# A triangular inverse in a decoder kernel: quadrant products replaced by block-diagonal 128x128 stationaries

## The diff under test

The masked Gram matrix is cut once more, by a mask of the diagonal blocks, into `Mx` (128 x 16 x 128, block diagonal). It is the stationary side of X at all levels; the level mask is applied by VectorE as X leaves PSUM, where ScalarE only copied. For Y the stationary side is `TTf`, the block-diagonal spread of the transposed inverse, which ScalarE (three blocks) and VectorE (one) now refresh after every level; its last refresh is needed only in the last substitution round. A product of half a group is 8 matmuls with 128x128 stationaries and 32 moving columns in place of 32 quadrant matmuls. Four convolution matmuls go ahead of the levels, the rest into levels 1 to 3. The exponential of the next group goes after level 2, and the convolution and `g` products use other banks, so that the wait for SiLU stands after the `g` products.

```diff
+        Mx = sb("Mx", [P, NT * NH, P], life=first)
         Bc = sb("Bc", [P, NT * NH, BLK], life=first)
-        Cl = sb("Cl", [P, LEVELS - 1, NT * NH, BLK], life=first)
         y2 = sb("y2", [P, NT, P], life=first)
-        c_in = Cl[:, :, :, :].rearrange("p l m c -> p (l m c)").rearrange("p (n c) -> p n c", c=P)
+        c_in = Mx
...
-        conv_bank = lambda t: (bkA[:, 0, :], bkA[:, 1, :], bkB[:, 1, 0, :], bkB[:, 1, 1, :])[t]
+        conv_bank = lambda t: (bkB[:, 1, 0, :], bkB[:, 1, 1, :], bkA[:, 0, :], bkA[:, 1, :])[t]
         turn_to = lambda t: (bkA[:, 0, :], bkA[:, 1, :], bkC[:, :], bkD[:, :])[t]
         gram_bank = lambda t, h: (bkA[:, 0, :], bkA[:, 1, :], bkC[:, :], bkD[:, :])[h] if t >= 2 else bkB[:, h // 2, h % 2, :]
+        g_bank = lambda t: (bkB[:, 0, 0, :], bkC[:, :], bkD[:, :], bkB[:, 0, 1, :])[t]
...
-                    pe.wait_ge(*at("D.trA", Now(g - 1), 2))
-                    pe.wait_ge(*at("D.trD", Now(g - 1), 2))
-                    pe.wait_ge(*at("D.msk", Now(g - 1), 5))
+                    pe.wait_ge(*at("D.msk", Now(g - 1), 2))
...
+        def betas_act(act, g):
             i = Now(g)
             act.wait_ge(*at("D.z", i, 1))
             nc.scalar.activation(ez, bkA[:, 0, 3 * P:3 * P + NT * NH], ACT.Exp, scale=-1.0).then_inc(sem("D.ez"), 1)
+
+        def silu_act(act, g):
+            i = Now(g)
             act.wait_ge(*at("D.qkv", i, 1))
             if g:
                 act.wait_ge(sem("v_out"), 16 * g)
                 act.wait_ge(*at("D.vkb", Now(g - 1), 1))
                 act.wait_ge(*at("D.qkn", Now(g - 1), 1))
-            for n, bank in enumerate((bkA[:, :, :], bkB[:, 1, :, :])):
+            for n, bank in ((1, bkA[:, :, :]), (0, bkB[:, 1, :, :])):
                 nc.scalar.activation(qkv[:, 2 * n:2 * n + 2, :], bank[:, :, 0:3 * P], ACT.Silu).then_inc(sem("D.silu"), 1)
...
             def block_products(bank, left, right, done):
-
                 for m in range(NT * NH // 2):
-                    for n in range(NU):
-                        r = quadrant(n)
-                        mm = nc.tensor.matmul(bank[r, m, :], left[r, m, :], right[r, m, :], start=True, stop=True, skip_group_check=True)
-                        if m == NT * NH // 2 - 1:
-                            mm.then_inc(done, 1)
-
-            def between(n):
-                if g + 1 < G:
+                    mm = nc.tensor.matmul(bank[:, m, :], left[:, m, :], right[:, m, :], start=True, stop=True, skip_group_check=True)
+                mm.then_inc(done, 1)
+
+            follows = g + 1 < G
+            if follows:
+                for n in range(4):
                     conv_pe(pe, g + 1, n)
-
             for l in range(1, LEVELS):
                 for a in range(2):
                     if l == 1:
                         pe.wait_ge(*at("D.msk", i, a + 3))
-                    pe.wait_ge(*at("D.cm", i, a + 1 if l == 1 else l + 1))
+                        pe.wait_ge(*at("D.cm", i, a + 1))
                     pe.wait_ge(*at("D.tc", i, 3 * (a + 1) if l == 1 else 2 * l + a + 3))
-                    block_products(X_bank(a), Cl[:, l - 1, half(a), :], Tc[:, half(a), :], sem("D.mmX"))
-                    between(4 * (l - 1) + a)
+                    block_products(X_bank(a), Mx[:, half(a), :], Tc[:, half(a), :], sem("D.mmX"))
+                    if follows and l < TAPS:
+                        conv_pe(pe, g + 1, 4 * l + a)
                 for a in range(2):
-                    if l > 1:
-                        pe.wait_ge(*at("D.tcT", i, 2 * (l - 2) + a + 1))
+                    pe.wait_ge(*at("D.TA", i, 3 * (2 * (l - 1) + a + 1)))
+                    pe.wait_ge(*at("D.TD", i, 2 * (l - 1) + a + 1))
                     pe.wait_ge(*at("D.xs", i, 2 * (l - 1) + a + 1))
-                    block_products(Y_bank(a), TcT[:, half(a), :], Xs[:, half(a), :], sem("D.mmY"))
-                    between(4 * (l - 1) + a + 2)
-            if g + 1 < G:
-                betas_pe(pe, g + 1)
+                    block_products(Y_bank(a), TTf[:, half(a), :], Xs[:, half(a), :], sem("D.mmY"))
+                    if follows and l < TAPS:
+                        conv_pe(pe, g + 1, 4 * l + a + 2)
+                if follows and l == 2:
+                    betas_pe(pe, g + 1)
 
             pe.wait_ge(*at("D.lt", i, 1))
             for t in range(NT):
-                pe.wait_ge(*at("D.expA", i, 4 + 4 * (t // 2 + 1)))
-                pe.wait_ge(*at("D.expD", i, 4 + 4 * (t // 2 + 1)))
-                if t == 2 and g + 1 < G:
-                    pe.wait_ge(*at("D.silu", Now(g + 1), 2))
+                pe.wait_ge(*at("D.expA", i, 4 + 2 * (t // 2 + 1)))
+                pe.wait_ge(*at("D.expD", i, 4 + 2 * (t // 2 + 1)))
                 for h in range(NH):
-                    mm = nc.tensor.matmul(bkB[:, t // 2, t % 2, h * P:(h + 1) * P], Tf[:, t * NH + h, :], LT[:, t * NH + h, :],
+                    mm = nc.tensor.matmul(g_bank(t)[:, h * P:(h + 1) * P], Tf[:, t * NH + h, :], LT[:, t * NH + h, :],
                                           start=True, stop=True)
                 mm.then_inc(sem("D.g"), 1)
 
+            if follows:
+                pe.wait_ge(*at("D.silu", Now(g + 1), 1))
             for n in range(NU):
+                if n == NU - 1:
+                    pe.wait_ge(*at("D.TA", i, 6 * LEVELS))
+                    pe.wait_ge(*at("D.TD", i, 2 * LEVELS))
                 for b in range(GB):
                     if n == 0:
-                        pe.wait_ge(*at("D.expA" if b else "D.expD", i, 14))
+                        pe.wait_ge(*at("D.expA" if b else "D.expD", i, 10))
                     else:
                         pe.wait_ge(*at("D.zz", i, 2 * (n - 1) + b + 1))
                     for t in (2 * b, 2 * b + 1):
...
+            act.wait_ge(s_memset, 14)
+
+            def turned_blocks(a):
+                for n in (0, 1, 2):
+                    r = quadrant(n)
+                    nc.scalar.copy(TTf[r, half(a), r], TcT[r, half(a), :]).then_inc(sem("D.TA"), 1)
+
             for a in range(2):
                 act.wait_ge(*at("D.msk", i, 5 if a else 2))
                 for n in (0, 1):
                     r = quadrant(n)
                     nc.scalar.copy(Bc[r, half(a), :], MT[r, 2 * a:2 * a + 2, :, r].rearrange("p t h c -> p (t h) c")).then_inc(sem("D.expA"), 1)
-            for l in range(1, LEVELS):
+                act.wait_ge(*at("D.tc", i, 3 * a + 2))
+                turned_blocks(a)
+            for l in range(1, LEVELS - 1):
                 for a in range(2):
-                    act.wait_ge(*at("D.mmX", i, NU * (2 * (l - 1) + a + 1)))
-                    nc.scalar.copy(Xs[:, half(a), :], X_bank(a)).then_inc(sem("D.xs"), 1)
-            act.wait_ge(s_memset, 14)
+                    act.wait_ge(*at("D.tcT", i, 2 * (l - 1) + a + 1))
+                    turned_blocks(a)
+                if l == 2 and g + 1 < G:
+                    betas_act(act, g + 1)
             for a in range(2):
-                act.wait_ge(*at("D.tcT", i, 2 * (LEVELS - 2) + a + 1))
-                for src, dst in ((TcT, TTf), (Tc, Tf)):
-                    for n in (0, 1):
-                        r = quadrant(n)
-                        nc.scalar.copy(dst[r, half(a), r], src[r, half(a), :]).then_inc(sem("D.expA"), 1)
+                act.wait_ge(*at("D.tc", i, 2 * (LEVELS - 1) + a + 5))
+                for n in (0, 1):
+                    r = quadrant(n)
+                    nc.scalar.copy(Tf[r, half(a), r], Tc[r, half(a), :]).then_inc(sem("D.expA"), 1)
             if g + 1 < G:
                 silu_act(act, g + 1)
             for t in (2, 3):
                 act.wait_ge(*at("D.g", i, t + 1))
-                nc.scalar.copy(LT[:, t * NH:(t + 1) * NH, :], bkB[:, t // 2, t % 2, :].rearrange("p (h c) -> p h c", h=NH)).then_inc(sem("D.expA"), 1)
+                nc.scalar.copy(LT[:, t * NH:(t + 1) * NH, :], g_bank(t).rearrange("p (h c) -> p h c", h=NH)).then_inc(sem("D.expA"), 1)
+            for a in range(2):
+                act.wait_ge(*at("D.tcT", i, 2 * (LEVELS - 2) + a + 1))
+                turned_blocks(a)
             if g + 1 < G:
                 values_turn_act(act, g + 1)
...
+            m_of = MT[:, :, :, 0:P].rearrange("p t h c -> p (t h) c")
             for a in range(2):
-                pool.wait_ge(*at("D.expA", i, 2 * a + 2))
-                pool.wait_ge(*at("D.expD", i, 2 * a + 2))
-                nc.gpsimd.tensor_tensor(Cl[:, 0, half(a), :], Bc[:, half(a), :], rows_of("level1", NT * NH // 2), ALU.mult).then_inc(sem("D.cm"), 1)
-            for l in range(2, LEVELS):
-                nc.gpsimd.tensor_tensor(Cl[:, l - 1, :, :], Bc[:, :, :], rows_of(f"level{l}", NT * NH), ALU.mult).then_inc(sem("D.cm"), 1)
-            nc.gpsimd.tensor_tensor(LT[:, :, :], MT[:, :, :, 0:P].rearrange("p t h c -> p (t h) c"),
-                                    dw("off").rearrange("p (o c) -> p o c", o=1).to_broadcast([P, NT * NH, P]),
```

(53 more changed lines are left out.)

## What the kernel has to compute

```python
c = 32
q, k = _l2norm(q), _l2norm(k)
v, kb = v * beta[..., None], k * beta[..., None]
attn = -(kb @ k^T) * strict_low                 # per chunk, 32x32
def row_body(i, a):                             # forward substitution
    upd = einsum('...k,...kj->...j', a[..., i, :], a)
    return a.at[..., i, :].add(where(col < i, upd, 0.0))
attn_inv = fori_loop(1, c, row_body, attn) + eye(c)
u, w = attn_inv @ v, attn_inv @ kb
def step(S, xs):
    q_i, k_i, u_i, w_i = xs
    attn_loc = (q_i @ k_i^T) * incl_low
    u_i = u_i - w_i @ S
    return (S + k_i^T @ u_i, q_i @ S + attn_loc @ u_i)
```

## The kernel as it stood

| | |
|---|---|
| median of 3 runs | 1427.43 us (1421.5 to 1430.27) |
| profiled execution | 1422.56 us, span 1420.8 us |
| TensorE matmul busy | 1065.2 us (75%), 12238 instructions |
| TensorE weight load busy | 659.5 us (46%) |
| VectorE, ScalarE busy | 704.7 us (50%), 528.7 us (37%) |
| GpSimd busy | 169.6 us (12%) |
| products of the levels, span 434 to 722 us | 4096 of the matmul instructions |

### Its profile

How to read it: one execution, slowest core, us unless ns; L and a number is a source line. 1 busy time by engine, 2 the same in 40 slices (tenths; PEclk the granted TensorE clock), 3 DMA queues, 4 the chain that set the end, 5 groups by cost and what they waited for, 6 DMA issues and landing times. The chain is left out here.

```text
span 1420.8 us, 28489 instructions
## 1 busy us (share of the span) xinstructions
PE 1065.2 (75%) x12238; PEld 659.5 (46%) x12238; DVE 704.7 (50%) x1683; ACT 528.7 (37%) x806; POOL 169.6 (12%) x134
## 2 busy tenths in 40 slices
PE   4788777776567878978574645553877799999997
PEld 2455554444344766948474313332555543333332
DVE  2366667778664432244432264555567644333343
ACT  1255666665421313113111222322565543333332
POOL 1121111110022121021300112110110000000000
PEclk9999999999878969689677555665899999999999
DMA  5622223330003000000303101701232000000000
GB/s 158 114 67 55 51 66 68 68 68 1 1 1 136 10 16 11 16 3 9 69 2 109 33 30 34 159 1 23 53 67 53 2 0 0 8 0 7 0 8 7
DMA packets 42303, 56.30 MB, mean 40 GB/s; under 512 B 3385, under 2 KB 38970, under 8 KB 39362
## 3 DMA queue, kind: packets, MB, share of 16 engines
q1 hardware_dynamic: 42178, 54.48, 16.6%
HBM read 39.79 MB, written 14.68 MB: 38 GB/s over the span
## 5 line engine op out<-in xcount | busy, mean ns | idle before, releaser
L963 DVE TENSOR_REDUCE mx<-bkA 128x4 f32<-128x512 f32 (+1 forms) x192 | 200.5, 1044 | 123.5 <-PE bkA L892 88.3
L1123 ACT ACTIVATE wide<-bkB 128x1024 f32<-128x1024 f32 x192 | 163.0, 881 | 98.8 <-PE bkB L929 69.5
L2233 ACT ACTIVATE pair<-bkB,MW 128x512 f32<-128x512 f32 x128 | 86.9, 687 | 167.2 <-PE bkB L2119 142.6
L2189 DVE TENSOR_TENSOR pair<-pair,bkA 128x1024 f32<-128x1024 f32 x64 | 77.6, 1220 | 126.7 <-PE bkA L2127 126.7
L2119 PE MATMUL bkB<-XT,MW 128*128 128x512 f32 x256 | 126.7, 617 | 0.0
L2139 PE MATMUL bkC<-pair,MW 128*128 128x512 f32 x256 | 121.4, 597 | 6.2 <-DVE pair L2189 6.2
L2139 PEld LDWEIGHTS bkC<-pair,MW 128*128 128x128 f32 x256 | 46.5, 189 | 64.9 <-issue 44.2
L916 PE MATMUL bkB<-nmT,sel 64*128 64x256 bf16 (+1 forms) x768 | 71.6, 265 | 0.2 <-ACT nmT L1115 0.2
L2119 PEld LDWEIGHTS bkB<-XT,MW 128*128 128x128 f32 x256 | 43.2, 188 | 45.8 <-issue 45.8
L884 PE MATMUL bkA<-ops 48*128 48x256 bf16 (+1 forms) x384 | 38.8, 286 | 33.4 <-DVE mx L963 27.9
L796 PE MATMUL bkD<-W,wide 128*128 128x128 f32 x16 | 4.5, 435 | 74.4 <-DVE wide L1718 74.4
(11 more groups left out here) (366 smaller groups left out, 2057.1 us busy)
## 6 DMA issues: line engine op xcount, KB each, us to landing
stack_scratch<-ups SPq DMA_DIRECT2D x24, 384.0 KB, 2.5
ops<-stack_scratch SPq DMA_DIRECT2D x84, 64.0 KB
pair<-stack_scratch SPq DMA_DIRECT2D x84, 64.0 KB
ops<-in_taps SPq DMA_DIRECT2D x2, 2048.0 KB, 10.7
MW<-in_MW SPq DMA_DIRECT2D x4, 1024.0 KB, 16.7
ops<-stack_scratch SPq DMA_DIRECT2D x12, 192.0 KB
pair<-stack_scratch SPq DMA_DIRECT2D x12, 192.0 KB
W<-in_W SPq DMA_DIRECT2D x1, 2179.0 KB, 8.7
```

The lines of the kernel that those rows point to most:

```text
L963: nc.vector.tensor_reduce(mx[:, b, qt, :, 2 * u:2 * u + 2], bkA[:, :, 0:2 * kw].rearrange("q a (h k) -> q a h k", h=2), AX.X, ALU.max).the ...
L1123: nc.scalar.activation(pT[:, n % 2, kt, :, 0:wd], bkB[:, kt, :, 0:wd], ACT.Exp, scale=SCALE).then_inc(sem("A.exp"), 1)
L2189: nc.vector.tensor_tensor(hT[:, n % 2, :, :], hr[:, n % 2, :, :], bkA[:, n % 2, :].rearrange("p (o t) -> p o t", o=1).to_broadcast([P, HID ...
L2233: nc.scalar.activation(hr[:, n % 2, f, :], bkB[:, n % 2, f, :], ACT.Relu, bias=mw("eb1")[:, 2 * (n % NE) + f:2 * (n % NE) + f + 1]).then_i ...
```

## Measured

Change in run time: +10.0%.

The changed kernel takes 1567.19 us (1564.06 to 1578.98), against 1426.59 us for the kernel before beside it: ratio 1.1003, 95% interval 1.0936 to 1.1071. The prediction was 1443 us. Its profiled execution has a span of 1566.8 us, with 22441 instructions in place of 28489.

A forecast was written before the change was run, and what follows sets the result against it. The prediction took TensorE's half-level products to set the pace where the change acts. Levels +42 us, tail -21 and second-group substitution -5 summed to +16 us, giving 1443 us, range 1427 to 1461.

The forecast's parts named there:

- 16 take about 1.83 us: Level products: with full 128x128 stationaries a half product is 16 loads, about 1.83 us, since 32 take 3.65 us at full clock.
- a loss that a pause had caused: Second group's substitution: 18.8 us at half clock after the pause before it; part may come back, -5 us.
- the strongest way out of the range: Denser TensorE holds full clock through all four substitutions and early levels: another 20 us return, 1423 us, a little faster.
- +42 us on the levels: Levels of all groups: about +10 us in the first, +14 each in the second and third, +4 in the last.
- 1.2 us more for each product: Levels: each half product is 1.2 us longer and on the path; fifteen of sixteen cost 18 us more per group.
- +4 us for the last group: Last group's levels, without convolutions: 31.8 us today at clock 0.51; dense loads need 15 x 1.83 = 27.5 us plus the first.
- the copies and masks fit under the next product: Levels: masking out of PSUM and the copies to block diagonals fit under the next product; no time added for them.
- 21 us back between the last product and the substitution: Tail, last level to substitution: 4 us instead of 9.3, so 5.5 saved three times and 4 in the last group.
- understated gain in the substitution: Second group's substitution, 18.8 us at half clock: part of it may come back, -5 us.

## Looking back

### Why the prediction was wrong

**The main cause is TensorE's clock.** The change turns each product of half a group in a level into 16 weight loads of 128x128, each for 32 moving columns. Under this stream the granted clock stays at 0.50 (1.2 GHz) from the second product to the end of the levels in all four groups, with TensorE busy in 67.10 of 67.10 us in the second group. The second to sixteenth products of the four groups, with the convolutions between them, take 253.0 us in place of 110.8. With the same loads and 128 moving columns in place of 32, the clock had a mean of 0.93 there, they took 142.1 us, and the kernel 1451.3 us in place of 1567.19. That is 116 of the 141 us of slowdown.

**The step that failed: "16 take about 1.83 us".** This is the prediction's price of the 16 weight loads of a product. It took it from a round of the substitution at full clock and used it for all products. Its own rows held the warning: the same 32 loads took 3.65 us in one group and 6.95 us in another. It read that half clock as a loss that a pause had caused, expected a denser TensorE to cure it, and had the opposite sign for the strongest way out of the range: more density, more clock, 1423 us. Measured was 3.41 us a product. A stream of this kind, loads with few columns behind them, did not raise the clock from 0.50, neither with 32 columns nor with 64 (1569.92 us). Nor did it keep it: with 128 columns in level 1 alone, level 2 ran at full clock with 32 columns, levels 3 and 4 fell back, and the kernel took 1513.33 us. No run shows why the narrow stream does this; widths between 64 and 128 columns were not tried.

The Trainium skill, TensorE: Matmul & The Clock Gate, section "Part 1: The HAM clock gate (the "warmup" mystery)", says that the default state is throttled and that activity releases the throttle, by how busy the engine has been. The rise under 128 columns agrees. The 67.10 us at 0.50 with matmul records end to end do not, if busy is read as the busy share of the profile; the measurement decides: busy time alone did not give the clock here.

**Right in kind, too large: the product with full stationaries is longer even at full clock.** At a high clock (128 columns) the fifteen products took 142.1 us against 110.8 before, 31 us more over the four groups. The prediction put +42 us on the levels, 1.2 us more for each product. At full clock a product with its convolution pair took 1.52 us before (532.56 to 534.08 us) and 2.44 us with full stationaries (551.66 to 554.10 us in the run with 128 columns), 0.9 us more. The +4 us for the last group does not follow from the prediction's own figures either: sixteen products at 1.83 us are 29.3 us, less than the 31.8 us it compared them with. Measured in that group at a high clock were 29.3 us for fifteen products against 27.1 before, +2 us. With the products alone put back on quadrants, and everything else as changed, the kernel took 1424.22 us, even with the kernel before.

**Missed: GpSimd beside VectorE.** The prediction said that the copies and masks fit under the next product. The masking out of PSUM does. But GpSimd now starts at once with a mask of 2.45 us and then a subtraction of 4.49 us, and VectorE's copy and level-0 mask, on which the second product waits, grew from 0.60 to 2.65 us and from 0.43 to 4.60 us. From the first product of the levels to the second it went from 18.0 to 40.4 us over the four groups, and the way to the first product from 39.9 to 46.8. With only the subtraction moved behind VectorE's work the mask took 0.43 us again, and first to second product 6.0 us a group in place of 10.1: about 17 of the 22 us are shown to be the subtraction's. That the rest, and the 7 us ahead of the first product, come from the copy beside GpSimd's mask is argued from the rows (2.65 us against 0.60) and was not tried. The Trainium skill, SBUF — State Buffer, section "Who interferes with whom", states that VectorE and GpSimd share a port pair as an exclusive lock, that a Vector instruction with two SBUF inputs contends with a GpSimd instruction that reads SBUF, and that copies can take the pair too. The level-0 mask has two inputs in SBUF and the other is a copy; both rows agree.

**Right: the shorter tail.** The prediction had 21 us back between the last product and the substitution. With the copies for the last round deferred, the exponential taken out and the SiLU wait behind the `g` products, last product to substitution fell from 38.3 to 21.0 us over four groups, 17 us. It is 14.8 us when the `g` products start at a high clock, with 128 columns in the levels. The substitution at half clock in the second group, 28.5 us from its first to its last matmul, became 19.3 us; over the stage that is 9.7 us, where the prediction had 5.

**The sum.** Longer products at a high clock +31, the clock +111, the ways to the first and second product +7 and +22, tail -17, substitution -10: +144 us in the stage. Without the clock term +33 are left, and the kernel with 128 columns, 1451.3 us, lies inside the range of 1427 to 1461 us. That it does is in part luck: the 29 us of the ways to the first and second product were not in the prediction's sum either, and its overstated levels (42 us for 31) and understated gain in the substitution (5 us for 10) make up for some of them. The range broke on the term of the clock.

### What to carry to other kernels

When small matmuls are merged into large stationaries with few moving columns, price them at both clock levels, and take the lower one unless rows of the same shape, of the same width and for as long, show the higher. TensorE's busy share does not tell the clock: read the granted clock of the stage beside it. Doing more columns behind the same loads is a cheap test of whether a stretch is held by the clock. And when work moves on GpSimd, list what VectorE does at that moment from SBUF, the on-chip memory that both read.

### What was not expected of the hardware

- The granted clock stood at 0.50 through 67.10 us in which TensorE was busy throughout (second group of the changed kernel), and rose when the `g` products with 128 columns came: in the last group that window of 6.00 us has a mean of 0.58 and the substitution after it, with 64 columns, ran 32 matmuls in 3.68 us.
- Against 32 moving columns behind the same loads, 64 gave nothing (1569.92 us) and 128 gave 116 us.
- A narrow stream kept a high clock for a while: after four products of 128 columns, four products of 32 columns took 1.87 us each, the fifth 1.95 us and the sixth 3.46 us, with no pause between. In the last group, which has no convolutions between its products, the clock fell in the third. The substitution of 64 columns held 1.00 for 19 us behind the `g` products, with matmuls of 128 columns between its rounds, and for 14.40 us in the last group without them. In the kernel before, the same substitution stood at 0.50 for 18.8 us in the second group, with TensorE busy throughout. Why one narrow stream outlasts the other is open; it was not tried.
